# Softmax probabilities transposed by one DMA per unit instead of by TensorE, in a latent-attention kernel

### What does this kernel compute?

```python
x = L0_attn_x                                   # (2, 512, 512) float32
xn = _layernorm(x, axis=-1)
# attention: 32 heads, 128 + 64 rope dims for queries, a 64-wide latent kv_c shared by all heads
q = _rms_norm(x @ wq_a.T, q_norm_w) @ wq_b.T
q_pe = _apply_rope(q_pe, cos[None, :, None, :], sin[None, :, None, :])
kv = x @ wkv_a.T
kv_c, k_pe = (kv[..., :KV_LORA], kv[..., KV_LORA:])
kv_up = _rms_norm(kv_c, kv_norm_w) @ wkv_b.T
k_nope, v = (kv_up[..., :QK_NOPE], kv_up[..., QK_NOPE:])
scores = (jnp.einsum('bshd,bthd->bhst', q_nope, k_nope) + jnp.einsum('bshd,btd->bhst', q_pe, k_pe)) * scale
scores = jnp.where(causal[None, None], scores, jnp.finfo(scores.dtype).min)
probs = jax.nn.softmax(scores, axis=-1)
out = jnp.einsum('bhst,bthd->bshd', probs, v).reshape(b, s, NH * V_DIM)
s = out @ wo.T
# gate: a linear layer with a routed low-rank part (8 experts, 2 taken)
g = _silu(_L0_ffn_ref(xn, ...))
return x + s * g
```

### What was edited?

The mask and the exponential now work in place or into PSUM: the row maximum writes the masked scores back to their bank, the exponential goes to a PSUM bank of its own. ScalarE and VectorE split the probabilities there, untransposed, into float16 high and low rows of one buffer per unit (20 blocks of 128 columns). When the four steps of a unit are in, SyncE issues one DMA transpose of the 128 x 2560 buffer, and TensorE reads the turned blocks eight steps behind (before: two). The products with the identity are gone. Scores wait for the exponential of two steps before instead of for its row maximum. The queue that carries the transpose is the one that carries the swaps of the queries, and the program puts the transpose ahead of the swap. The block normalisation and its transposes move back by half a block or more, the drain at the end is reordered, and some constants share memory with start-up tiles.

```diff
+LAG = 8
+NPT = 4
+UB = NQ * (NQ + 1)
...
-    if s % 8 == 5 and OPI * it + s // 8 >= 1:
-        out.append(("OT", OPI * it + s // 8 - 1))
+    if s % 8 == 2 and OPI * it + s // 8 >= 2:
+        out.append(("OT", OPI * it + s // 8 - 2))
...
-DRAIN.insert(2, ("OT", NO - 1))
+DRAIN.insert(4, ("OT", NO - 1))
+DRAIN.insert(0, ("OT", NO - 2))
...
-        sBank, tBank, oBank, rBank = bank[0:2], bank[2:4], bank[4:6], bank[6:8]
+        sBank, pBank, oBank, rBank = bank[0:2], bank[2:4], bank[4:6], bank[6:8]
...
-        Ph = [sb(f"probsTh{i}", [P, S], f16) for i in range(4)]
-        Pl = [sb(f"probsTl{i}", [P, S], f16) for i in range(4)]
+        PQ = [sb(f"probsHL{i}", [P, UB * P], f16) for i in range(2)]
...
+        PT = [sb(f"probsT{i}", [P, UB, P], f16) for i in range(NPT)]
...
+            def transpose_probs(u):
+
+                sp.wait_ge(s_pl, NQ * (u + 1))
+                if u >= NPT:
+                    sp.wait_ge(s_PV, NQ * (u - NPT + 1))
+                sp.dma_start_transpose(PT[u % NPT][:, :, :], PQ[u % 2][:, :]).then_inc(s_pt[u % NPT], 16)
+
+            def step(k, s):
+                if s % NQ == NQ - 2:
+                    transpose_probs(UPI * k + s // NQ)
                 for kind, p in fillers(k, s):
                     if kind == "q":
-                        swap(it, p)
+                        swap(k, p)
...
                 if n >= 2:
-                    pe.wait_ge(s_max, W(it, n - 1, SPI))
+                    pe.wait_ge(s_exp, W(it, n - 1, SPI))
                 for m, (a, k) in enumerate(((qh, kTh), (qh, kTl), (ql, kTh))):
...
-            def transposes(it, n):
-                pe.wait_ge(s_exp, W(it, n + 1, SPI))
-                if n >= 2:
-                    pe.wait_ge(s_pl, W(it, n - 1, SPI))
-                for k in range(n % NQ + 1):
-                    mm = pe.transpose(tBank[n % 2][:, k * P:(k + 1) * P], Pr[n % 4][:, k * P:(k + 1) * P], ident[:, :])
-                mm.then_inc(s_T, 1)
-
             def times_latents(it, n):
...
-                pe.wait_ge(s_pl, W(it, n + 1, SPI))
+                if qt == 0:
+                    pe.wait_ge(s_pt[u % NPT], W(it, 16 * (u // NPT + 1), 16 * UPI // NPT))
...
                 for k in range(qt + 1):
-                    for a, c in ((Ph, ch), (Ph, cl), (Pl, ch)):
-                        mm = pe.matmul(dst, a[n % 4][:, k * P:(k + 1) * P], c[:, b * NQ + k, :],
+                    for a, c in ((k, ch), (k, cl), (qt + 1 + k, ch)):
+                        mm = pe.matmul(dst, PT[u % NPT][:, qt * (qt + 1) + a, :], c[:, b * NQ + k, :],
                                        start=(m == 0), stop=(m == last))
...
             def step(it, k, s):
                 n = SPI * k + s
-                transposes(it, n)
                 if n + 2 < NN:
                     scores(it, n + 2)
                 for kind, i in fillers(k, s):
                     fill[kind](it, i)
-                if n >= 2:
-                    times_latents(it, n - 2)
+                if n >= LAG:
+                    times_latents(it, n - LAG)
...
-                act.activation(Pr[n % 4][:, 0:w], Pr[n % 4][:, 0:w], ACT.Exp, bias=nmax[:, n % 8:n % 8 + 1],
+                if n >= 2:
+                    act.wait_ge(s_pl, W(it, n - 1, SPI))
+                act.activation(pBank[n % 2][:, 0:w], sBank[n % 2][:, 0:w], ACT.Exp, bias=nmax[:, n % 8:n % 8 + 1],
...
             def high_probs(it, n):
-                w = (n % NQ + 1) * P
-                act.wait_ge(s_T, W(it, n + 1, SPI))
-                if n >= 4:
-                    act.wait_ge(s_PV, W(it, n - 3, SPI))
-                act.activation(Ph[n % 4][:, 0:w], tBank[n % 2][:, 0:w], ACT.Copy, scale=PS).then_inc(s_ph, 1)
+                u, qt = unit_of(n), n % NQ
+                o, w = qt * (qt + 1) * P, (qt + 1) * P
+                act.wait_ge(s_exp, W(it, n + 1, SPI))
+                if qt == 0 and u >= 2:
+                    act.wait_ge(s_pt[(u - 2) % NPT], W(it, 16 * ((u - 2) // NPT + 1), 16 * UPI // NPT))
+                act.activation(PQ[u % 2][:, o:o + w], pBank[n % 2][:, 0:w], ACT.Copy, scale=PS).then_inc(s_ph, 1)
...
                 n = SPI * k + s
-                high_probs(it, n)
+                if n + 1 < NN:
+                    high_probs(it, n + 1)
...
-                if n >= 4:
-                    dve.wait_ge(s_T, W(it, n - 3, SPI))
-                dve.tensor_tensor_reduce(Pr[n % 4][:, 0:w], sBank[n % 2][:, 0:w], mask[:, S - w:S], -1.0, 3e38,
+                dve.tensor_tensor_reduce(sBank[n % 2][:, 0:w], sBank[n % 2][:, 0:w], mask[:, S - w:S], -1.0, 3e38,
...
-                dve.scalar_tensor_tensor(out=Pl[n % 4][:, 0:w], in0=tBank[n % 2][:, 0:w], scalar=PS,
-                                         in1=Ph[n % 4][:, 0:w], op0=ALU.mult, op1=ALU.subtract).then_inc(s_pl, 1)
+                dve.scalar_tensor_tensor(out=PQ[u % 2][:, o + w:o + 2 * w], in0=pBank[n % 2][:, 0:w], scalar=PS,
+                                         in1=PQ[u % 2][:, o:o + w], op0=ALU.mult, op1=ALU.subtract).then_inc(s_pl, 1)
...
-                low_probs(it, n)
-                if s % 8 == 3 and n > 8:
-                    normalise_block(it, OPI * k + s // 8 - 1)
+                if n + 1 < NN:
+                    low_probs(it, n + 1)
+                if s % 8 == 0 and n >= 2 * 8:
+                    normalise_block(it, OPI * k + s // 8 - 2)
```

More of the change, by code:

```diff
@@ L123, in attention_kernel @@
         bank = [ctx.enter_context(nc.psum_tensor(f"bank{i}", [P, 512], f32)) for i in range(8)]
-        sBank, tBank, oBank, rBank = bank[0:2], bank[2:4], bank[4:6], bank[6:8]
+        sBank, pBank, oBank, rBank = bank[0:2], bank[2:4], bank[4:6], bank[6:8]
+        baseBank = bank[2:6]
         ident = sb("ident", [P, P])
@@ L130, in attention_kernel @@
         SQ = sb("SQ", [P, S])
[L131 to L134, removed]
         kvcol = sb("kvcol", [P, 1])
@@ L154, in attention_kernel @@
         hwT = sb("hwT", [P, NT, P])
+        hw = gate[:, NT - 2:NT, :].rearrange("p a (t c) -> p (a t) c", t=4)
         w1raw = Wbuf[:, 0:KD * C1].rearrange("p (k c) -> p k c", k=KD)
@@ L192, in attention_kernel @@
         s_S, s_max, s_exp = sem("scores"), sem("row_max"), sem("row_exp")
-        s_T, s_ph, s_pl = sem("probsT"), sem("probsT_high"), sem("probsT_low")
+        s_ph, s_pl = sem("probs_high"), sem("probs_low")
+        s_pt = [sem(f"probs_transposed{i}") for i in range(NPT)]
         s_PV, s_ri, s_o = sem("latent_out"), sem("row_sums_inverted"), sem("latent_out_normed")
@@ L233, in attention_kernel @@
         kvw_s = st("kvw_s", [P, KL])
-        hw = st("hw", [P, NT, NE * R])
+        CK, SK = st("CK", [P, NQ, ROPE]), st("SK", [P, NQ, ROPE])
+        qwb, kvwb = st("qwb", [P, QL]), st("kvwb", [P, KL])
         start_ctx.close()
@@ L239, in attention_kernel @@
         sig = [t[:, :] for t in q32 + qs + [CQ, SQ, bbb, lbT]]
-        Pr = [sb(f"probs{i}", [P, S]) for i in range(4)]
         osb = [sb(f"osb{i}", [P, NQ, P]) for i in range(2)]
@@ L295, in swap @@
                 sp.dma_start(qs[i][KL + 1:P:2, :], q32[i][KL:P:2, :]).then_inc(s_sw[i], 16)
-            def step(it, k, s):
+            def transpose_probs(u):
[6 more added lines that the diff above has]
+                    transpose_probs(UPI * k + s // NQ)
                 for kind, p in fillers(k, s):
                     if kind == "q":
-                        swap(it, p)
+                        swap(k, p)
                 for kind, p in fillers(k, s - 3) if s >= 3 else ():
                     if kind in ("A", "M") and p + 2 < NP:
-                        sp.wait_ge(s_drained, W(it, DR[kind, p], DPI))
+                        sp.wait_ge(s_drained, DR[kind, p])
                         if kind == "A":
[L306 to L312, removed]
+                            sp.wait_ge(s_wr, p + 1)
+                        load(k, p, p + 2, 0 if kind == "A" else 1)
+            for k in range(NI):
                 for s in range(SPI):
[L314 to L317, removed]
+                    step(k, s)
             sp.wait_ge(s_drained, DR["M", NP - 1])
@@ L456, in base @@
                 if t >= 2:
-                    pe.wait_ge(s_based, t - 1)
-                base_products(tBank[t % 2], t, True).then_inc(s_base, 1)
+                    pe.wait_ge(s_qkl, NT - 2 + t - 1)
+                base_products(baseBank[t], t, True).then_inc(s_base, 1)
             def linear(it, t):
@@ L497, in times_latents @@
                 b, h, ob = (u // 2) % 2, u % 2, u // 2
-                pe.wait_ge(s_pl, W(it, n + 1, SPI))
+                if n == 0:
+                    pe.wait_ge(s_based, NB)
+                if qt == 0:
+                    pe.wait_ge(s_pt[u % NPT], W(it, 16 * (u // NPT + 1), 16 * UPI // NPT))
                 if h == 0 and qt == 0 and ob >= 2:
@@ L555, in _ @@
             base(3)
-            pe.wait_ge(s_based, NB)
             for s in range(SPI):
@@ L563, in _ @@
                 step(NI - 1, NI - 1, s)
-            for n in (NN - 2, NN - 1):
```

(28 more changed lines are left out.)

### What does the profiler show before the change?

The page is one execution under the profiler, slowest core; times in us unless marked ns, Lnnn a source line. Parts: engine busy times, 40 slices in busy tenths (PEclk is TensorE's granted clock), DMA queues, the critical chain, the costliest instruction groups (busy, mean ns, idle before and its releaser), DMA issues.

```text
span 572.6 us, 14134 instructions
## 1 busy us (share of the span) xinstructions
PE 537.8 (94%) x4624; PEld 430.1 (75%) x4624; DVE 400.6 (70%) x1155; ACT 385.3 (67%) x1050; POOL 370.7 (65%) x317
## 2 busy tenths in 40 slices
PE   4888899999999999999999999999999999999854
PEld 3766777877887878778877887788878887888643
DVE  6987674487666766676667767766676667766877
ACT  3533674478567866787578767876688668866750
POOL 0646475467747775777757865786678667874365
PEclk9999999999999999999999999999999999999998
DMA  8530010032102320131013100320033002200043
GB/s 283 183 115 1 10 52 10 11 93 61 52 19 58 97 50 10 50 110 50 10 50 101 51 18 18 105 79 18 9 93 76 33 18 60 61 19 21 1 147 148
DMA packets 16019, 35.12 MB, mean 61 GB/s; under 512 B 3376, under 2 KB 4016, under 8 KB 15856
## 3 DMA queue, kind: packets, MB, share of 16 engines
q1 hardware_dynamic: 15552, 33.70, 20.1%
q10 hardware_dynamic: 432, 1.00, 0.5%
HBM read 24.60 MB, written 2.10 MB: 47 GB/s over the span
## 4 chain that ended last, share of the span: by engine, by line
PE 82%; DVE 11%; issue 3%; ACT 2%; DMA 1%; POOL 0%; SPq 0%; ACTq 0%; POOLq 0%
PE bank L483 20%; PE bank L430 14%; PE bank L492 13%; PE bank L402 13%; PE bank L505 10%; PE bank L411 3%; PE bank L387 2%; PE bank L419 2%; PE bank L446 2%; PE bank L467 1%; PE bank L351 1%; DVE probs L1034 1%; DVE acc L1084 1%; DMA xin<-in_x 1%; DVE probsTl L1041 1%
## 5 line engine op out<-in xcount | busy, mean ns | idle before, releaser
L1034 DVE CUSTOM_DVE_ANT_0 probs<-bank,mask 128x128 f32<-128x128 f32 (+3 forms) x256 | 124.5, 487 | 122.1 <-PE bank L483 119.8
L654 ACT ACTIVATE probs<-probs,nmax 128x128 f32<-128x128 f32 (+3 forms) x256 | 143.8, 562 | 86.2 <-DVE nmax L1034 84.8
L791 POOL TENSOR_TENSOR ql<-q,qh 128x512 fp32r<-128x512 f32 x64 | 82.6, 1291 | 134.9 <-ACT qh L647 134.0
L663 ACT ACTIVATE probsTh<-bank 128x128 f16<-128x128 f32 (+3 forms) x256 | 109.2, 426 | 36.4 <-PE bank L492 33.6
L1041 DVE SCALAR_TENSOR_TENSOR probsTl<-bank,probsTh 128x128 f16<-128x128 f32 (+3 forms) x256 | 124.2, 485 | 9.5 <-ACT probsTh L663 7.9
L492 PE MATMUL bank<-ident,probs 128*128 128x128 f32 x640 | 120.6, 287 | 6.1 <-DVE probsTl L1041 2.9
L505 PEld LDWEIGHTS bank<-ch,probsTh 128*128 128x128 f16 x640 | 58.1, 98 | 57.5 <-issue 40.3
L483 PE MATMUL bank<-kTh,qh 128*128 128x128 f32 (+3 forms) x256 | 100.9, 394 | 0.0
L505 PE MATMUL bank<-ch,probsTh 128*128 128x64 f16 x640 | 84.9, 196 | 0.0
L765 POOL TENSOR_TENSOR q<-q,CQ 64x512 f32<-64x512 f32 x61 | 78.2, 1282 | 9.6 <-POOL QWl L755 2.7
L505 PE MATMUL bank<-ch,probsTl 128*128 128x64 f16 x640 | 83.0, 193 | 0.0
(11 more groups left out here) (135 smaller groups left out, 1077.9 us busy)
## 6 DMA issues: line engine op xcount, KB each, us to landing
Wbuf<-in_wp SPq DMA_DIRECT2D x16, 576.0 KB, 4.0
qs<-q SPq DMA_DIRECT2D x122, 64.0 KB, 2.0
Wbuf<-in_wp SPq DMA_DIRECT2D x16, 448.0 KB, 3.6
xin<-in_x SPq DMA_DIRECT2D x8, 256.0 KB, 4.8
Wbuf<-in_x SPq DMA_DIRECT2D x1, 2048.0 KB, 9.0
out<-acc SPq DMA_DIRECT2D x8, 256.0 KB, 2.0
Wbuf<-in_wb SPq DMA_DIRECT2D x1, 1024.0 KB, 8.5
Wbuf<-in_w ACTq DMA_DIRECT2D x2, 456.0 KB, 5.3
```

What stands on the lines that cost most here:

```text
L654: act.activation(Pr[n % 4][:, 0:w], Pr[n % 4][:, 0:w], ACT.Exp, bias=nmax[:, n % 8:n % 8 + 1], scale=-1.0, accum_out=sums[:, (u // 2) % 4, ...
L663: act.activation(Ph[n % 4][:, 0:w], tBank[n % 2][:, 0:w], ACT.Copy, scale=PS).then_inc(s_ph, 1)
L791: pool.tensor_tensor(ql[u % 4][:, :], q32[u % 2][:, :], qh[u % 4][:, :].bitcast(f32), ALU.subtract)\
L1034: dve.tensor_tensor_reduce(Pr[n % 4][:, 0:w], sBank[n % 2][:, 0:w], mask[:, S - w:S], -1.0, 3e38, ALU.add, ALU.min, nmax[:, n % 8:n % 8 + ...
```

### How fast was the old version?

| | |
|---|---|
| median of 3 runs | 576.08 us (576.06 to 577.69) |
| the profiled execution | 574.41 us, span 572.6 us |
| granted TensorE clock | 0.997 |
| TensorE products / weight loads | 537.8 us (94%) / 430.1 us (75%) |
| VectorE / ScalarE / GpSimd | 400.6 (70%) / 385.3 (67%) / 370.7 us (65%) |
| DMA, mean over the span | 61 GB/s |

### What did the forecast say?

TensorE, busy 94% of the span, was taken to bound the 256 steps: 576.1 - 74.4 (identity products) + 20 (exponential waits) + 14 (transpose waits) + 4 (longer end) = 540 us, range 508 to 625.

### What happened to the run time?

Slower: a run takes 5.1% more time than it did.

The changed kernel takes 607.89 us (601.91 to 612.16) against 576.28; it is 5.1% slower, by a ratio of 1.051 with a 95% interval of 1.046 to 1.056. The profiled execution has a span of 604.5 us at a mean granted clock of 0.945 (0.997 before).

What follows compares the result with a forecast made beforehand.

Steps and rivals of the forecast that it cites:

- 14 us for the waits of the DMA transpose: SyncE's queue, transpose ahead of the query's swap: unpriced by any row, its waits were allowed to add 14 us.
- 6.4 us from the end of the copy to the end of the rope: Query swap: issue, 2.0 us landing, three GpSimd passes of 1.28 us; must fit five steps, 8.0 us at new pace.
- The products with the identity leave TensorE whole, nothing replaces them: TensorE, ten products a unit: 13% of its chain, 74.4 us, goes; a unit falls from 7.58 to about 6.4 us.
- the forecast allowed 4 us for it: End of the kernel: the longer end was expected to add 4 us.
- Scores that wait for an exponential give 20 us back: Loop TensorE, VectorE, ScalarE: scores wait for the exponential of two steps before, returning 20 us of the gain as waits.
- The strongest way to the other side: Transpose holds the swap 4 us, GpSimd late, ScalarE stands; 8.3 us a unit, near 622 us; slower given 0.33.
- the hoped-for 6.4 us a unit: Pace of a unit without its ten identity products on TensorE: about 6.4 us, from 7.58.

### Why the kernel got slower, and where the prediction failed

**The main cause is the order of three DMA issues on SyncE.** The changed kernel puts the DMA transpose of a unit ahead of the two swaps of the next query. Issuing one transpose keeps SyncE for 3.1 us (median of 64), so the swaps of a finished query copy go out some 3 us late; GpSimd, which finishes the rope, waited 104.9 us for them over the run (2.4 before), ScalarE waited for GpSimd, and TensorE for both. With the swaps put first and nothing else changed, the kernel took 563.1 us instead of 606.3 (the median without its longest execution; 607.9 with it): the order costs 43.2 us. From the other side: the kernel before, with its TensorE products kept and only a hold of 2.27 us put ahead of each pair of swaps, went from 576.3 to 597.6 us and from 7.64 to 7.97 us per unit of four steps. Its granted clock stayed at 1.00 between 100 and 500 us, as did that of the changed kernel with the swaps first, which issues every transpose; so neither the lower clock of the changed kernel nor the transposes' traffic is needed to explain the slowdown.

The sums, with every step a run of its own: 576.3 before; 553.7 with the change but no transpose issued (-22.7, timing only, as the products then read unturned rows); 563.1 with the transpose behind the swaps (+9.4); 606.3 with it ahead of them (+43.2). The forecast was 540, 66 us below: 39 us of that are the transposes, which cost 9.4 + 43.2 = 52.6 us where 14 were allowed, and 28 us are the products taken off TensorE, which gained 22.7 us where 74.4 - 20 - 4 = 50.4 were expected. The first of the two turned a gain into a loss.

Point by point:

- *14 us for the waits of the DMA transpose.* **This is the step that failed.** The forecast saw the transpose ahead of the swap, had no row for its cost, and set 14 us; measured, it is 43.2 us for the order and 9.4 us for the rest. It had counted 6.4 us from the end of the copy to the end of the rope, against five steps, which are 1.25 units. That was short by about 0.8 us already: in its own row the rope began at 305.77, 3.35 us after the copy's end at 302.42, since GpSimd was still busy with another query, and with three passes of 1.28 us that makes 7.2. In the changed kernel it is 9.7 us from the copy's end to ScalarE's split of the query, and 9.7 / 1.25 is 7.8 us a unit, near the 7.95 measured.
- *The products with the identity leave TensorE whole, nothing replaces them: -74.4 us, 1.16 us a unit.* This failed too, with a smaller price. They did leave, but 13% of the chain was taken as time won. With no transpose issued at all the kernel gains 22.7 us. Of the 51.7 us between, about 8 us are the end: from the last swap to the end it takes 54.3 us instead of 46.6, where the forecast allowed 4 us for it. The rest is the pace: the unit fell from 7.64 to 7.18 us and not to 6.4. TensorE's work fell by 0.82 us a unit (from 7.60 to 6.77) and not by 1.16, and its idle time rose from 0.04 to 0.41 us. In that run its products stood 11.2 us for exponentials and 8.7 us for split queries; which loop between the engines sets the 7.18 us was not settled.
- *Scores that wait for an exponential give 20 us back.* As the cause of the slowdown this is ruled out: letting them wait for the row maximum again left the time at 607.4 us. The 20 us themselves were not measured: with the swaps first the same edit took the kernel from 563.1 to 571.0 us, but it also makes the row maximum wait for the bank of two steps before.
- *The strongest way to the other side: a hold of 4 us, (6.4 + 4) / 1.25 = 8.3 us a unit, 622 us.* That mechanism is what happened, and it had been given one chance in three. The hold was some 3 us; with it the forecast's own sum gives (6.4 + 3) / 1.25 = 7.5 us a unit, less than the 7.95 measured, since the 6.4 was short. The rows before the change already hinted at a price: by that sum every microsecond of hold costs up to 0.8 us per unit once the slack is gone, and at the hoped-for 6.4 us a unit the slack was 1.6 us (8.0 less 6.4), less than the 2.0 us that a single swap, with a tenth of the data, took to land.

The Trainium skill, page "DMA: Bandwidth & Descriptors", section "Rules for kernel authors", says that spreading DMAs over several issuing engines brings no bandwidth and only saves issue time of the sequencer. Issue time is thus a cost of its own, beside the data path, and the trace agrees: behind a transpose a swap still landed 2.1 us after its own issue (2.0 before), while the issue itself came some 3 us late.

The longer end can be read from the changed kernel's last stretch. Four lines of its timeline, then the line of the kernel before that answers to the last:

```profile
570.37 1.28 ACT L736 ACT_TABLE_LOAD   x1
...
575.84 0.57 ACT L634 ACTIVATE OTh<-bank 128x512 fp32r<-128x512 f32 x1
...
578.35 0.69 DVE L948 TENSOR_TENSOR OTl<-bank,OTh 128x512 fp32r<-128x512 f32 x1
...
579.18 0.77 PE L436 MATMUL bank<-Mh,OTh 128*128 128x512 f32 x1 [6.50 <-DVE OTl L948]
```
```profile
546.20 0.47 PE L430 MATMUL bank<-Mh,OTh 128*128 128x512 f32 x1 [0.85 <-DVE OTl L941]
```

The transposed output of the last block but one is now split behind all the sigmoids on ScalarE and behind two gate products on VectorE, and TensorE is idle for 6.5 us before the first output projection of the drain. Its waits for such splits add up to 9.0 us, 4.0 before, which accounts for 5 of the 7.8 us by which the end grew.

### What carries over to other kernels?

Work that is taken off the bounding engine has to be issued by somebody. Before a large DMA goes into a queue, list what that issuing engine does next and whom that feeds: a small transfer on a chain with little slack belongs ahead of a large one that has slack (here two swaps ahead of a transpose that is read six steps later). And a share of the chain is not yet a gain (here 74.4 us of chain and 22.7 us gained with no transpose at all): first work out at what pace the next loops (copy, swap, rope, split) close, then subtract.

### What did the runs show of the hardware?

- Issuing a DMA transpose of a 128 x 2560 float16 buffer kept SyncE for 3.1 us (2.9 to 4.2), where a plain swap of 64 KB took 0.46 to 0.60 us in the medians. It landed 4.9 us after its issue began.

```profile
L305 SPq DMA_TRANSPOSE probsT<-probsHL x64: 2927/3097/4222, 69.9 to 571.1; - x64
```

- The 64 transposes brought 165,888 packets more, 2,592 for each, all under 512 B, and raised the queue's share of the DMA engines' time from 20.1% of 572.6 us to 59.3% of 604.5: (358.5 - 115.1) / 64 = 3.8 us for 0.66 MB, about 172 GB/s, if the other traffic took as long as before, against 33.70 MB in 115.1 us, 293 GB/s, for all that the queue moved before, in larger packets. The Trainium skill, page "Advanced Engine Details and Errata", section "X-Bar Transpose (TRN2)", has transposes as fast as regular DMAs; here they took 1.7 times as long per byte.
- TensorE's granted clock: 1.00 in the middle of the kernel before and 0.96 from 90 to 570 us of the changed one, where TensorE was busy for 425 of the 480 us. After the 6.5 us of idleness in the drain the output products ran at 0.63 us each, at a granted clock of 0.50 from 579.0 to 582.5 us, the lower level (1.2 GHz), and then at 0.39 again (2.4 GHz).
